# Second attention of a two-layer transformer block: the order of three pieces on TensorE within a pipeline step

## The chip, the cores and the metric

The kernel runs on one core of one Trainium2 chip, as one launch. The metric is the device time of that launch in microseconds (us). Engines are called by the profile's names: PE is TensorE, DVE is VectorE, ACT is ScalarE, POOL is GpSimd, SP is the queue that issues most DMAs.

## The reference, cut to what matters

Sixteen sequences of 128 tokens with 256 features go through two layers. Each layer is a cross-attention with a residual, and a feed-forward part with a residual. The change lies in the attention of the second layer:

```python
def _L1_xattn_ref(q, latent_kv, Wq, Wkv_expand, Wout):     # 16 heads of 16, context of 64 features
    qp = q @ Wq.T
    k, v = jnp.split(latent_kv @ Wkv_expand.T, 2, axis=-1)
    ...
    scores = jnp.einsum('bhqd,bhkd->bhqk', qh, kh) * inv_sqrt_d
    scores = jnp.where(causal, scores, jnp.finfo(scores.dtype).min)
    attn = jax.nn.softmax(scores, axis=-1)
    out = jnp.einsum('bhqk,bhkd->bhqd', attn, vh)
    return out.transpose(0, 2, 1, 3).reshape(b, sq, H) @ Wout.T
x = x + _L1_xattn_ref(_layernorm(x), ctx_512, L1_xattn_Wq, L1_xattn_Wkv_expand, L1_xattn_Wout)
x = x + _L1_ffn_ref(_layernorm(x), ...)                    # FP8-rounded activations and weights
```

## The kernel before, in words

The four parts run one after the other, each as a software pipeline written out by hand. All engines execute the same list of steps; in each step an engine runs its own list of functions, and each function works on the item that its lag gives. Semaphores alone tie the engines together, so what an engine issues in a step is done in that order, and a wait holds all that stands behind it on that engine.

The second attention has 64 items, four for each sequence; an item is four heads of one sequence. A group of the loop has 16 steps (four sequences), there are 4 groups, and the steps repeat every 8 (two sequences, here called a half). Group 0 is written out, groups 1 to 3 are a loop, and the steps after the last group drain the pipeline. A step of a half is called by its number modulo 8. TensorE's pieces, with their lag in steps and the names used below:

- **project** (steps 0, 1, 2): queries and keys of the next two sequences, through L453 to L455 (12 products a step) and L727.
- **scores3** (L745 the mask, L752 the products; even steps): the scores of two items, into two PSUM banks.
- **turn_weights** (L808, L814; group 0 only, 11 steps): transposes of feed-forward weights for the fourth part.
- **mix3**, lag 8 (L781, four products of 32 columns, shown as x8): values times the turned exponentials of an item, from the buffer probT3 into bank 5.
- **turn_back**, lag 9 (L795, steps 0 and 4): four transposes of the mixed sequence, into bank 7.
- **transpose3**, lag 6 (L766, every step): four 128x128 transposes of an item's exponentials, into the single bank 4.
- **project_out** (L824 at steps 1 and 5, L831 at steps 2 and 6): turns the normalised context and projects it.

The other engines, in the order of a step. DVE: **row_max3** (L1489), in group 0 **weights_lo** (L1535, L1537), **normalise3** (L1510, L1513; steps 0 and 4, after turn_back), **probs_out3** (L1500, which copies bank 4 into probT3), **add3** (L1527, after L831), **quantise_x** (L1554 to L1570, four parts in four steps). ACT: copies of project's results (L924), **exps3** (L1117), **mixed_out** (L924, steps 3 and 7: bank 5 into the buffer mixed), **ctx_out3** (L924, steps 1 and 5).

The waits on which the order bears, for step i:

- transpose3 of step i needs bank 4 free: DVE's copy of step i-1 (`t3_out`). Its exponentials are two steps old.
- mix3 of step i needs DVE's copy of step i-2. At steps 0 and 4 it starts a new sequence and also needs ACT's mixed_out of the step before (`m3_out`), since it overwrites bank 5. turn_back, at the same steps, needs that same mixed_out.
- DVE's copy of step i needs transpose3 of step i (`t3_mm`), and mix3 of step i (`o3_mm`), since probT3 has two buffers and that product reads the one which is overwritten.

Of the kernel before, what the change touches and what calls it, by code (L numbers as in the profile page):

```python
# [61 lines left out]
def build(nc, a, out):  # L62
    with ExitStack() as ctx:
# [164 lines left out]
        def bank(i):  # L228
            return ps[:, i, :]
# [63 lines left out]
        def wait(eng, s, v):  # L293

            if isinstance(v, int) and v <= 0:
                return
            eng.wait_ge(s, v)
# [21 lines left out]
        def stage(g, i, lag, steps, groups=NG):  # L319

            if isinstance(g, int):
                f = g * steps + i - lag
                if f < 0 or f >= groups * steps:
                    return None
                return f // steps, f % steps
            back = -((i - lag) // steps)
            return g - back, (i - lag) % steps
# [119 lines left out]
        def _(pe):  # L447
# [268 lines left out]
            def project(g, i):  # L716
                s = stage(g, i, 0, STEPS3, NG3)
                if s is None or i % 8 > 2:
                    return
                grp, u = s[0], i % 8  # L720
                half = 2 * grp + i // 8
                wait(pe, pj_out, 3 * half + u)
                tok = bass.ds(half * GT, GT)
                for ct in range(DC):
                    o = bank(6)[:, ct * GT:(ct + 1) * GT]
                    if u == 2:
                        last = mm(o, wkv1[:, ct * P:(ct + 1) * P], ctxT[:, tok])  # L727
                    else:
                        for c in range(DC):
                            last = mm3(o, wqm_hi[:, c, ct, u, :], wqm_lo[:, c, ct, u, :],  # L730
                                       xn_hi[:, c, tok], xn_lo[:, c, tok], c == 0, c == DC - 1)
                last.then_inc(pj_mm, 1)

            def scores3(g, i):
                s = stage(g, i, S3, STEPS3, NG3)
                if s is None or s[1] % ROWS3 != 0:
                    return
                grp, k = s
                f, half, b = STEPS3 * grp + k, 2 * grp + k // 8, k // 4 % 2
                banks = range(k % 4, k % 4 + ROWS3)  # L740
                if k % 8 == 0:
                    pe.wait_ge(pj_out, 3 * half + 3)
                wait(pe, s3_exp, f - 4 + ROWS3)
                for w in banks:
                    mm(bank(w), identb[:], mask[:].rearrange("p k l -> p (k l)"), start=True, stop=False)  # L745
                t = slice(b * P, (b + 1) * P)
                for ct in range(DC):
                    for e in range(2):
                        o = 2 * ct + e
                        for w in banks:  # L750
                            r = slice(32 * w, 32 * w + 32)
                            last = mm(bank(w)[:, o * P:(o + 1) * P], q3[r, k // 8, e, ct, t], k3[r, k // 8, ct, t],  # L752
                                      start=False, stop=(o == 3))
                            if o == 3:
                                last.then_inc(s3_mm, 1)

            def transpose3(g, i):
                s = stage(g, i, T3, STEPS3, NG3)
                if s is None:
                    return  # L760
                grp, k = s
                f = STEPS3 * grp + k
                pe.wait_ge(s3_exp, f + 1)
                wait(pe, t3_out, f)
                for o in range(4):
                    last = nc.tensor.transpose(bank(4)[:, o * P:(o + 1) * P], prob3[:, k % 4, o, :], ident[:])  # L766
                last.then_inc(t3_mm, 1)

            def mix3(g, i):
                s = stage(g, i, O3, STEPS3, NG3)  # L770
                if s is None:
                    return
                grp, k = s
                f, b, w = STEPS3 * grp + k, 4 * grp + k // 4, k % 4
                pe.wait_ge(t3_out, f + 1)
                if w == 0:
                    pe.wait_ge(vseq_ready, b + 1)
                    wait(pe, m3_out, b)
                for o in range(4):
                    h = 8 * (o // 2) + 2 * w + o % 2  # L780
                    last = mm(bank(5)[32 * o:32 * o + 32, w * P:(w + 1) * P], vseq[:, k // 4 % 2, h, :],  # L781
                              probT3[:, k % 2, o, :])
                last.then_inc(o3_mm, 1)

            def turn_back(g, i):
                s = stage(g, i, R3, STEPS3, NG3)
                if s is None or s[1] % 4 != 3:
                    return
                b = 4 * s[0] + s[1] // 4
                pe.wait_ge(m3_out, b + 1)  # L790
                wait(pe, y3_add, b)
                if isinstance(g, int):
                    pe.wait_ge(w4_lo, W_TURNS)
                for w in range(4):
                    last = nc.tensor.transpose(bank(7)[:, w * P:(w + 1) * P], mixed[:, w, :], ident[:])  # L795
                last.then_inc(r3_mm, 1)

            def turn_weights(g, i):
                if not isinstance(g, int) or g > 0 or i >= W_TURNS:
                    return  # L800
                pe.wait_ge(w4_quant, 1)
                wait(pe, w4_lo, i)
                if i < 4 * DC:
                    j, hc, part = i // 4, i // 2 % DC, i % 2
                    for k in range(4 * part, min(NF, 4 * part + 4)):
                        n = FCH[k][1]
                        o = (k - 4 * part) * P
                        last = nc.tensor.transpose(bank(7)[:, o:o + n], wgu_n[0:n, NF * j + k, hc * P:(hc + 1) * P],  # L808
                                                   ident[0:n, 0:n])
                else:  # L810
                    for q in range(2):
                        at, n = FCH[2 * (i - 4 * DC) + q]
                        for c in range(DC):
                            last = nc.tensor.transpose(bank(7)[0:n, q * D + c * P:q * D + (c + 1) * P],  # L814
                                                       wd_n[:, c, at:at + n], ident[:])
                last.then_inc(w4_mm, 1)

            def project_out(g, i):
                s = stage(g, i, U3, STEPS3, NG3)
                if s is not None and s[1] % 4 == 3:  # L820
                    b = 4 * s[0] + s[1] // 4
                    pe.wait_ge(o3_out, b + 1)
                    for c in range(DC):
                        last = nc.tensor.transpose(bank(7)[:, c * P:(c + 1) * P], ctx3[:, c * P:(c + 1) * P], ident[:])  # L824
                    last.then_inc(u3_mm, 1)
                s = stage(g, i, Y3, STEPS3, NG3)
                if s is not None and s[1] % 4 == 3:
                    b = 4 * s[0] + s[1] // 4
                    pe.wait_ge(u3_out, b + 1)
                    for c in range(DC):  # L830
                        last = mm(bank(7)[:, D:2 * D], ctx3T[:, c, :], wout1[:, c, :],  # L831
                                  start=(c == 0), stop=(c == DC - 1))
                    last.then_inc(y3_mm, 1)

            def body3(g, i):
                project(g, i)
                scores3(g, i)
                turn_weights(g, i)
                mix3(g, i)
                turn_back(g, i)  # L840
                transpose3(g, i)
                project_out(g, i)

            pipeline(pe, NG3, STEPS3, body3)


# [1054 lines left out]
```

## Time and profile before

| what | value |
|---|---|
| device time, median of 3 runs | 1071.51 us (1070.27 to 1076.61) |
| the profiled execution's own time | 1072.61 us |
| its span, first to last instruction | 1070.8 us |
| PE busy over the span | 966.1 us |
| mean granted TensorE clock over the span | 0.949 of full speed |
| second attention in that span | about 749 to 972 us |

The profiled execution is 1.1 us over the median. Times such as 842.26 are us from the start of its span.

### The profile page before, as it was taken

Reading aid. Unit: us, or ns where it says so; the run is one execution under the profiler, and the core shown is the slowest. Engines: PE = TensorE matmul, PEld = TensorE weight load, DVE = VectorE, ACT = ScalarE, POOL = GpSimd, SP = SyncE. Lnnn points to the kernel's source line nnn. Section 1 sums busy time; section 2 is a strip of 40 time slices with the busy share of each in tenths; the row PEclk is TensorE's granted clock in tenths of the full one; section 3 lists DMA queues with packets and bytes.
Section 4 is the critical chain, followed back from the end, with each engine's and each line's share of the span. In section 5 each row is a group of like instructions: output and inputs, shape, how many; then the busy total and the mean of one; then the engine's idle time right before and its main releaser. Section 6 shows DMA issues by size and latency. Waiting matters only on the chain.

```text
span 1070.8 us, 21388 instructions
## 1 busy us (share of the span) xinstructions
PE 966.1 (90%) x7492; PEld 804.1 (75%) x7492; DVE 709.1 (66%) x1438; ACT 453.2 (42%) x1365; POOL 395.5 (37%) x446
## 2 busy tenths in 40 slices
PE   3999999999999999996877999998689999977996
PEld 3888888888888888875766978796566666655885
DVE  5577675758585858564998343423348887887985
ACT  2634353434343434353531434443445555543553
POOL 3066464645464645433942434441001000101331
PEclk9899999999999999998987999996689999998998
DMA  9220000000000000001120000000000000000000
GB/s 378 66 114 2 1 1 0 0 0 0 0 0 0 0 0 0 0 1 53 31 54 1 1 1 0 0 0 0 1 2 2 1 0 0 0 2 0 21 20 40
DMA packets 5385, 21.14 MB, mean 20 GB/s; under 512 B 1849, under 2 KB 2113, under 8 KB 4385
## 3 DMA queue, kind: packets, MB, share of 16 engines
q1 hardware_dynamic: 4224, 18.51, 4.6%
q0 software_dynamic: 544, 1.44, 0.5%
q10 hardware_dynamic: 576, 0.66, 0.2%
q8 instruction: 24, 0.39, 0.2%
q14 instruction: 17, 0.13, 0.0%
HBM read 18.51 MB, written 2.10 MB: 19 GB/s over the span
## 4 chain that ended last, share of the span: by engine, by line
PE 53%; issue 18%; DVE 16%; POOL 5%; ACT 5%; DMA 1%; DVEq 0%; ACTq 0%; POOLq 0%
PE ps L453 7%; PE ps L455 5%; PE ps L454 5%; PE ps L588 5%; POOL hT_lo L1772 4%; PE ps L523 4%; PE ps L540 3%; PE ps L569 2%; PE ps L752 2%; PE ps L766 2%; DVE arena L1263 2%; PE ps L554 2%; PE ps L880 1%; DVE arena L1500 1%; PE ps L907 1%
## 5 line engine op out<-in xcount | busy, mean ns | idle before, releaser
L1691 POOL TENSOR_TENSOR arena<-arena 96x256 f32<-96x256 f32 x256 | 209.0, 836 | 215.6 <-DVE arena L1263 215.4
L948 ACT ACTIVATE arena<-ps,arena 128x128 f32<-128x128 f32 x256 | 90.6, 365 | 198.3 <-DVE arena L1273 186.7
L1262 DVE TENSOR_TENSOR arena<-ps,rope_c 96x512 f32<-96x512 f32 x128 | 87.8, 686 | 129.7 <-PE ps L455 129.5
L453 PE MATMUL ps<-xn_lo,wc_hi 128*96 (+1 forms) x512 | 154.1, 301 | 1.0 <-ACTq L316 0.9
L924 ACT ACTIVATE arena<-ps 128x256 f32<-128x256 f32 (+2 forms) x260 | 109.9, 480 | 101.8 <-PE ps L554 44.7
L455 PE MATMUL ps<-xn_hi,wc_hi 128*96 (+1 forms) x512 | 143.5, 280 | 0.0
L454 PE MATMUL ps<-xn_hi,wc_lo 128*96 (+1 forms) x512 | 143.1, 279 | 0.0
L1772 POOL TENSOR_TENSOR hT_lo<-arena,hT_hi 128x512 fp32r<-128x512 f32 x64 | 83.8, 1332 | 111.1 <-ACT hT_hi L1059 111.0
L1117 ACT ACTIVATE late<-ps,arena 128x128 f32<-128x128 f32 x256 | 73.2, 369 | 89.1 <-DVE arena L1489 89.1
L453 PEld LDWEIGHTS ps<-xn_lo,wc_hi 128*96 128x96 f32 x512 | 82.3, 161 | 29.0 <-issue 18.5
L1389 DVE SCALAR_TENSOR_TENSOR x<-ps,arena,x 128x256 f32 (+1 forms) x128 | 53.0, 475 | 73.1 <-PE ps L455 73.0
L1058 ACT ACTIVATE arena<-ps,arena 128x512 f32<-128x512 f32 x64 | 44.1, 689 | 118.9 <-PE ps L455 117.9
L1263 DVE TENSOR_TENSOR arena<-ps,rope_s 96x512 f32<-96x512 f32 x128 | 86.6, 677 | 0.0
L453 PE MATMUL ps<-fc_lo,hT_hi 128*128 128x256 f32 x256 | 74.5, 291 | 10.7 <-POOL hT_lo L1772 8.6
L454 PEld LDWEIGHTS ps<-xn_hi,wc_lo 128*96 128x96 f32 x512 | 82.7, 161 | 0.4
L455 PEld LDWEIGHTS ps<-xn_hi,wc_hi 128*96 128x96 f32 x512 | 82.8, 162 | 0.0
L1287 DVE TENSOR_TENSOR arena<-arena 128x512 f32<-128x512 f32 x64 | 77.5, 1210 | 2.2
L454 PE MATMUL ps<-fc_hi,hT_lo 128*128 128x256 f32 x256 | 73.9, 289 | 0.0
L455 PE MATMUL ps<-fc_hi,hT_hi 128*128 128x256 f32 x256 | 73.7, 288 | 0.0
L523 PE MATMUL ps<-arena,wqk 96*64 96x256 f32 x512 | 69.4, 386 | 0.0
L453 PE MATMUL ps<-xn_lo,fc_hi 128*128 (+1 forms) x128 | 54.9, 429 | 14.1 <-DVE fc_lo L1333 9.0
L1795 POOL TENSOR_TENSOR late<-late,epst 128x1 f32<-128x1 f32 x16 | 3.0, 191 | 165.0 <-DVE late L1555 165.0
(206 smaller groups left out, 2242.9 us busy)
## 6 DMA issues: line engine op xcount, KB each, us to landing
arena<-in_L_ffn_fc_w SPq DMA_DIRECT2D x2, 2048.0 KB, 9.9
x<-in_x SPq DMA_DIRECT2D x2, 1024.0 KB, 7.6
arena<-in_L_xattn_Wq SPq DMA_DIRECT2D x2, 1024.0 KB, 12.6
arena<-in_L_xattn_Wo SPq DMA_DIRECT2D x1, 2048.0 KB, 22.9
out_x<-x SPq DMA_DIRECT2D x4, 512.0 KB, 2.6
arena<-in_L_xattn_w_kc_q SPq DMA_DIRECT2D x2, 768.0 KB, 14.1
arena<-in_L_xattn_W_qr SPq DMA_DIRECT2D x1, 768.0 KB, 17.1
arena<-in_L_ffn_w_down SPq DMA_DIRECT2D x1, 704.0 KB, 4.2
```

What stands on the lines that cost most here:

```text
L453: mm(o, w_hi, m_lo, start=start, stop=False)
L454: mm(o, w_lo, m_hi, start=False, stop=False)
L455: return mm(o, w_hi, m_hi, start=False, stop=stop)
L523: last = mm(bank(BB)[64 * h:64 * h + 64, 0:GT], wqk[:, 2 * p + h, half, :], roped[:, p % 2, h, half * GT:(half + 1) * GT], start=(half == ...
L924: return nc.scalar.activation(o, i, ACT.Copy)
L948: last = nc.scalar.activation(prob[:, p % 4, k, :], bank(SB + k // 2)[:, (k % 2) * P:(k % 2 + 1) * P], ACT.Exp, bias=nmax[:, p % 2, k:k + ...
L1117: last = nc.scalar.activation(prob3[:, k % 4, o, :], bank(k % 4)[:, o * P:(o + 1) * P], ACT.Exp, bias=nmax3[:, k % 4, o:o + 1])
L1262: V.tensor_tensor(t1[:, h, :], q, rc, ALU.mult)
L1263: V.tensor_tensor(t2[:, h, :], q, rs, ALU.mult).then_inc(q_scaled, 1)
L1287: V.tensor_tensor(prob[:, p % 4], prob[:, p % 4], rinv[:, p % 2, :].unsqueeze(2).to_broadcast([P, 4, P]), ALU.mult).then_inc(p_norm, 1)
L1691: last = G.tensor_tensor(roped[:, p % 2, h, lo:lo + GT], t1[:, h, lo:lo + GT], t2[:, h, other:other + GT], ALU.add)
L1772: G.tensor_tensor(hT_lo[:, e % 2, m, :], hT[:, m, :], hT_hi[:, e % 2, m, :].bitcast(F32), ALU.subtract).then_inc(h_lo, 1)
```

## The change

In each step of the second attention, TensorE issues an item's four transposes before the mixing products and the turn back, rather than after them. Nothing is added or removed, and the other engines' lists are as they were.

```diff
--- before.py
+++ after.py
@@ -836,9 +836,9 @@
                 project(g, i)
                 scores3(g, i)
                 turn_weights(g, i)
+                transpose3(g, i)
                 mix3(g, i)
                 turn_back(g, i)
-                transpose3(g, i)
                 project_out(g, i)
 
             pipeline(pe, NG3, STEPS3, body3)
```

PE's rows at steps 4 and 5 of a half in the loop (in brackets the semaphores waited for; `m3_out` is ACT's mixed_out, `t3_out` DVE's copy, `o3_out` DVE's normalise3). Before:

```order
L752 MATMUL ps<-arena 128x128 x8
L777 REGISTER_ALU [waits t3_out]
L781 MATMUL ps<-arena,late 32x128 [waits m3_out,vseq_ready]
L781 MATMUL ps<-arena,late 32x128 x3
L795 MATMUL ps<-ident,late 128x128 [waits y3_add,m3_out]
L795 MATMUL ps<-ident,late 128x128 x3
L763 REGISTER_ALU
L766 MATMUL ps<-ident,late 128x128 [waits t3_out,s3_exp]
L766 MATMUL ps<-ident,late 128x128 x3
L781 MATMUL ps<-arena,late 32x128 [waits t3_out]
```

The same place after the change:

```order
L752 MATMUL ps<-arena 128x128 x8
L763 REGISTER_ALU
L766 MATMUL ps<-ident,late 128x128 [waits t3_out,s3_exp]
L766 MATMUL ps<-ident,late 128x128 x3
L777 REGISTER_ALU [waits t3_out]
L781 MATMUL ps<-arena,late 32x128 [waits m3_out,vseq_ready]
L781 MATMUL ps<-arena,late 32x128 x3
L795 MATMUL ps<-ident,late 128x128 [waits y3_add,m3_out]
L795 MATMUL ps<-ident,late 128x128 x3
L763 REGISTER_ALU
L766 MATMUL ps<-ident,late 128x128 [waits t3_out,s3_exp]
```

Step 4's transposes now stand between the scores and the wait for mixed_out, and step 5's come straight behind the turn back, with step 5's mixing products behind them.

PE's rows from step 7 of a half to the next half's step 0 (L453 to L455, the next half's project, follow where the piece ends). Before:

```order
L781 MATMUL ps<-arena,late 32x128 [waits t3_out]
L781 MATMUL ps<-arena,late 32x128 x3
L763 REGISTER_ALU
L766 MATMUL ps<-ident,late 128x128 [waits t3_out,s3_exp]
L766 MATMUL ps<-ident,late 128x128 x3
L297 ISA
```

After:

```order
L763 REGISTER_ALU
L766 MATMUL ps<-ident,late 128x128 [waits t3_out,s3_exp]
L766 MATMUL ps<-ident,late 128x128 x3
L781 MATMUL ps<-arena,late 32x128 [waits t3_out]
L781 MATMUL ps<-arena,late 32x128 x3
L297 ISA
```

The mixing products of step 7 now stand between the transposes, which wait for DVE's copy of step 6, and the project of the next half.

## Rows read from the trace of the kernel before

**Rows 1.** The page's busy us, share of the span and instructions by engine.
```profile
PE 966.1 (90%) x7492; PEld 804.1 (75%) x7492; DVE 709.1 (66%) x1438; ACT 453.2 (42%) x1365; POOL 395.5 (37%) x446
```

**Rows 2.** Stretches: us, busy and count of each engine, granted clock, DMA.
```profile
826.00:850.00 24.00, 21.58 (x226) 15.61 (x225) 19.82 (x55) 13.02 (x43) 2.22 (x6) 1.00 0.00 1
850.00:874.00 24.00, 22.34 (x216) 15.97 (x214) 18.91 (x52) 11.79 (x38) 2.21 (x6) 0.93 0.00 0
```

**Rows 3.** Chain of waits: start, us, what; half of 850 to 874 us.
```profile
849.76 0.63 PE ps L766 x4
...
861.24 0.88 PE ps L831 x4
...
863.34 0.70 DVE arena L1489
...
865.29 0.50 ACT late L924
```

**Rows 4.** Waits of 800 to 960 us: who for whom, total, times, longest.
```profile
PE ps L781 <- ACT late L924: 11.7, 8, 2.6
...
PE ps L766 <- DVE arena L1500: 4.4, 9, 0.8
```

**Rows 5.** Timeline, PE, step 7; brackets hold idle time ahead and its releaser.
```profile
849.11 0.43 PE L781 MATMUL ps<-arena,late 128*32 128x128 f32 x8
849.76 0.63 PE L766 MATMUL ps<-ident,late 128*128 128x128 f32 x4 [0.23 <-DVE arena L1500]
```

**Rows 6.** Timeline, PE and DVE, steps 0 and 1.
```profile
830.34 0.66 PE L795 MATMUL ps<-ident,late 128*128 128x128 f32 x4
...
830.84 0.60 PE L766 MATMUL ps<-ident,late 128*128 128x128 f32 x4
831.03 0.26 DVE L1510 RECIPROCAL arena<-ps 128x16 f32<-128x16 f32 x1 [0.26 <-PE ps L795]
...
831.73 0.68 DVE L1500 COPY arena<-ps 128x512 f32<-128x512 f32 x1
...
832.79 0.43 PE L781 MATMUL ps<-arena,late 128*32 128x128 f32 x8
```

**Rows 7.** Timeline, PE and DVE, steps 4 to 6.
```profile
842.26 0.43 PE L781 MATMUL ps<-arena,late 128*32 128x128 f32 x8 [1.28 <-ACT late L924]
...
842.62 0.66 PE L795 MATMUL ps<-ident,late 128*128 128x128 f32 x4
...
843.64 0.43 PE L781 MATMUL ps<-arena,late 128*32 128x128 f32 x8
844.01 0.68 DVE L1500 COPY arena<-ps 128x512 f32<-128x512 f32 x1
...
844.84 0.63 PE L766 MATMUL ps<-ident,late 128*128 128x128 f32 x4 [0.77 <-DVE arena L1500]
...
846.05 1.16 PE L752 MATMUL ps<-arena 32*128 32x128 f32 x16
...
848.34 0.68 DVE L1489 TENSOR_REDUCE arena<-ps 128x4 f32<-128x512 f32 x1
```

**Rows 8.** Timeline, PE, steps 11 to 13 of group 0.
```profile
792.77 0.63 PE L766 MATMUL ps<-ident,late 128*128 128x128 f32 x4 [2.05 <-DVE arena L1500]
...
796.67 1.06 PE L766 MATMUL ps<-ident,late 128*128 128x128 f32 x4
797.66 0.50 PE L781 MATMUL ps<-arena,late 128*32 128x128 f32 x8
798.60 0.63 PE L766 MATMUL ps<-ident,late 128*128 128x128 f32 x4 [0.45 <-DVE arena L1500]
```

**Rows 9.** Timeline, PE, last transposes and what follows them.
```profile
962.45 0.63 PE L766 MATMUL ps<-ident,late 128*128 128x128 f32 x4 [1.19 <-DVE arena L1500]
```

**Rows 10.** Timeline, PE, step 4 of two other halves.
```profile
818.94 0.42 PE L781 MATMUL ps<-arena,late 128*32 128x128 f32 x8 [1.35 <-ACT late L924]
...
865.92 0.51 PE L781 MATMUL ps<-arena,late 128*32 128x128 f32 x8 [1.35 <-ACT late L924]
```

## The prediction, before the result was known

> **What bounds the kernel now.** I read four views: the page, the stretches of the second attention, its chain of waits, and the timeline of single steps. Over the whole span PE is the busiest engine [rows 1], but in a half of 24 us neither PE (about 22 us) nor DVE (19 to 20 us) is busy throughout [rows 2]. The chain of waits shows why [rows 3]: it changes engine twice in each half. From the transposes of step 7 (849.76) to L831 of step 2 (861.24 to 862.1) it is PE's own work in a row. Then it goes through DVE (add3, then row_max3 of step 3 at 863.34) and ACT (exps3, then mixed_out at 865.29 to 865.8) back to PE's mixing products of step 4. Behind those come turn_back, DVE's normalise3 and copy of step 4, and from there DVE's own queue up to its copy of step 6, for which the next transposes of step 7 wait. So each half has a **PE stretch** of some 12 us (steps 7 to 2) and a **DVE stretch** of the same length (steps 3 to 6). A piece that is moved costs or saves time where it lies in the PE stretch or behind the wait that opens it. In the DVE stretch it has slack.
>
> The waits of PE at its moved pieces are of two kinds [rows 4]: mixing products for mixed_out (8 times, 11.7 us in all), and transposes for DVE's copy (9 times, 4.4 us). All others of the 54 steps in that window don't wait there.
>
> **The units.** The eight rows of mixing products take a slot of 0.36 us on PE (842.26 to 842.62), and turn_back and transposes together 1.02 us (842.62 to 843.64), so 0.5 us for four transposes [rows 7]. From the end of DVE's copy (844.01 + 0.68 = 844.69) to the transposes that wait for it (844.84) pass 0.15 us [rows 7].
>
> **Steps 7 and 0, the first term.** Before, the mixing products of step 7 run at 849.11, while DVE's copy of step 6 isn't done yet, and the transposes then still sit idle 0.23 us and start at 849.76 [rows 5]. They are free: the wait covers them. After the change they stand behind the transposes, and project and everything else in the PE stretch behind them. The transposes start at the same time, since DVE's copy sets it. So the PE stretch starts 0.36 us later. I count five such places, where step 7's transposes wait and project follows (826, 850, 874, 897 and 922 us): 5 x 0.36 = **1.8 us**. In the half before 803 us the transposes don't wait, and at 945 us no project follows and DVE is late anyway, so neither counts.
>
> **Steps 0 and 1, the second term.** In the PE stretch the step's pieces change places at no cost in PE's own time, but turn_back of step 0 now stands behind the transposes and ends 0.5 us later. DVE waits for it: its reciprocal starts at 831.03, after 0.26 us of idle time, and its copy at 831.73 [rows 6]. Both shift by 0.5, so the copy ends at 831.73 + 0.5 + 0.68 = 832.91 and step 1's transposes can start at 833.06. PE is at that point at 832.79, where the mixing products stand now [rows 6]. That is a new wait of 0.27 us, and the rest of the shift is covered by project's 12 products. Six halves have it (from 803 to 922 us): 6 x 0.27 = **1.6 us**. The bounds are 0 (DVE catches up, or the slot is the 0.36 of the mixing products) and 0.5 (no cover at all), so 0 to 3.0. DVE's shift itself goes no further, because it waits again for the scores of step 2.
>
> **Steps 4 to 6, no cost.** At step 4 PE is idle 1.28 us for mixed_out, then issues mixing products, turn_back, transposes and step 5's mixing products, and is idle 0.77 us again for DVE's copy of step 4 [rows 7]. After the change step 4's transposes fit into the first idle time: they need DVE's copy of step 3, which is done by 841.1, and end before 842.26. mixed_out, the mixing products and turn_back don't move, nor does DVE's copy, which is queued behind normalise3. So step 5's transposes still start at 844.84, and what was gained in the first idle time is only waited off in the second, which grows from 0.77 to some 1.5 us. Step 5's mixing products come behind them and push the scores of step 6 by 0.36 us, from 847.21 to 847.57 at their end. DVE gets to them at 848.34 [rows 7], so 0.77 us of slack is left. If that cover were gone the piece would cost 0.36 us in each half, 3 us in all.
>
> One rule of the Trainium skill bears on what stands behind a waiting transpose ("TensorE: Matmul & The Clock Gate", section "Step-by-step: what each phase is for"): the queue pulls weight loads ahead of running matmuls, but matmuls stay in program order. By it the mixing products can't slip past the waiting transposes, so the first term stands. The trace agrees: in the order of before they never start out of their turn, and their slot leaves no gap for loads (0.36 us, with the products themselves shown 0.43 us long [rows 7]). Could they pass, the first term and the 0.4 us at the end would be zero, and the sum 3.2 us.
>
> **DVE's copy, no cost.** It now waits for the step's mixing products, which come last, instead of for the transposes. Both pieces together take the same slot, so it is released at the same time where PE was busy. Where the transposes were held by the copy before it, it is released 0.36 us later; the loop from copy to copy is then 0.68 + 0.15 + 0.5 + 0.36 = 1.7 us, and a step takes 3 us.
>
> **Group 0, the third term.** Here the chain runs through PE at steps 11 to 15. Step 11's transposes wait 2.05 us for DVE [rows 8], and the mixing products of that step ran in that wait: +0.36. At step 12 turn_back now comes behind the transposes, which run at half clock there and take a slot of 0.99 us (796.67 to 797.66), of which I take 0.85, since DVE's copy no longer waits for them at its end: +0.85 on normalise3, the copy and step 13's transposes (798.60, they wait for it). Step 13's mixing products at 797.66 lost their cover too: +0.36. In sum **1.6 us**, between 0.7 (step 11 and step 13 alone) and 1.9. Steps 8 to 10 of this group wait for weights_lo in turn_weights, which doesn't move, and cover both pieces.
>
> **The end, the fourth term.** Behind the last transposes (962.45, held by DVE's copy) [rows 9] the normalised context is turned and projected, and the feed-forward part starts from there. The mixing products of that step slip in between: **0.4 us**.
>
> **The clock, no term but a spread.** The granted clock fell to half (2.4 to 1.2 GHz) in some halves and not in others. 24 us at a mean of 0.93 are 3.4 us at half clock, so at most 1.7 us of lost work in each [rows 2]; as part of it may lie in slack, I estimate 1 us. In each case PE had stood idle at step 4 just before, but the same 1.35 us of idle time stand at 818.94 with no fall and at 865.92 with one [rows 10], so the length alone doesn't settle it. Three halves of the steady part have a fall. After the change the first idle time is shorter (some 0.8 us, and 0.5 us of transposes in it) and the second longer (1.5 us in one piece). I take the number of falls as unchanged.
>
> **The sum.** 1.8 + 1.6 + 1.6 + 0.4 = 5.4 us. Against the profiled execution that is 1072.6 + 5.4 = 1078.0. That execution is 1.1 us over the median, so for a median I take 1071.5 + 5.4 = **1076.9**. One per cent is 10.7 us, about what a measurement of this kernel can tell from no change.
>
> **Rivals.**
> 1. *More clock falls, slower than before by over 1%.* The mechanism is the 1.5 us of idle time between turn_back and step 5's transposes. If the clock falls after it in each half, scores of step 6, its transposes and L831 run at half speed, the slack of 0.77 us is used up, and up to 1.7 us come on top in each of seven halves. With three present falls of about 1 us gone that is 1076.9 + 11.9 - 3 = 1086. It decides above four halves with the full price. For it: the idle time is longer than any that PE has at step 4 now. Against it: an idle time of 2.05 us stands in [rows 8] too, and PE is idle no longer in total. A milder form, falls at some stops with about 1 us each, gives 1080.
> 2. *Fewer falls.* The first idle time, ahead of which the falls stand now, is partly filled. If the three falls go, 3 us go with them: 1074, and with the second term at zero 1072.
> 3. *A real gain.* The transposes moved into the first idle time are off PE's path for good. It needs that step 5's transposes don't wait for DVE, which [rows 4] and [rows 7] speak against. Then 8 x 0.5 = 4 us are gained, and with fewer falls and none of the lost covers it is 1071.5 - 4 - 3 = 1064.
> 4. *The transposes wait in every step* and the mixing products lose their cover 62 times: 1071.5 + 62 x 0.36 = 1094. It would need DVE's copy to be late in each step, while 9 of 54 are [rows 4].
>
> **How the numbers follow.** Forecast as worked out (1074 to 1079): 0.6. Milder clock falls, 1079 to 1083: 0.12. Rival 1 in full: 0.08. Rival 2, 1070 to 1074: 0.13. Rival 3: 0.05. Rival 4: 0.02. The range 1070 to 1083 takes in all but the full rival 1, rival 3 and rival 4. Slower by over 1% (above 1082.2) are rival 1 and rival 4 and a tail of the milder form: 0.12. Faster by over 1% (below 1060.8) is only the far end of rival 3: 0.02. The rest, 0.86, is within 1%.
>
> **What the profile after would show.** The first term: in step 7 the mixing products behind the transposes, and project 0.36 us later behind the transposes than now. The second: step 1's transposes with an idle time of some 0.3 us for DVE's copy, and DVE's wait for turn_back in step 0 longer by 0.5 us. Steps 4 to 6: transposes inside the wait for mixed_out, which is split; an idle time of 1.5 us before step 5's transposes; row_max3 of step 6 not waiting. The chain of waits keeps its two stretches, and a half is 0.6 us longer. The forecast is wrong if row_max3 of step 6 waits for PE, if step 5's transposes start at once, or if the granted clock of the halves changes by more than one or two falls.

## The result and the profile after

The changed kernel takes 1100.05 us (median of 4 runs, 1094.52 to 1103.63), the kernel before 1072.68 us (median of 4) on the same chip. The ratio is 1.0238, 95% interval 1.0213 to 1.0263: **27 us slower**, where 5.4 us and no more than 1083 were forecast.

The profiled execution spans 1101.8 us against 1070.8. The page's busy times, to set beside [rows 1]:

```profile
PE 988.0 (90%) x7469; PEld 813.4 (74%) x7492; DVE 711.8 (65%) x1438; ACT 453.5 (41%) x1365; POOL 394.9 (36%) x446
```

The same work keeps PE busy 22 us longer. The stretches of the second attention (us, busy and count of PE, PEld, DVE, ACT, POOL, then the granted clock) say why; they answer to [rows 2]:

```profile
826.00:850.00 24.00, 21.32 (x168) 14.99 (x169) 15.39 (x42) 10.31 (x32) 1.10 (x3) 0.79 0.01 1
850.00:874.00 24.00, 21.30 (x208) 14.74 (x211) 19.07 (x51) 11.93 (x39) 2.22 (x6) 1.00 0.00 1
...
897.00:921.00 24.00, 21.40 (x188) 14.71 (x190) 16.42 (x43) 11.02 (x37) 2.21 (x6) 0.86 0.00 0
921.00:945.00 24.00, 21.18 (x178) 14.66 (x180) 17.45 (x49) 9.52 (x33) 1.66 (x5) 0.86 0.00 0
```

Before, the lowest of these was 0.93. The timeline of PE at steps 4 to 7 of one such half, which answers to [rows 7] and [rows 5]:

```profile
903.88 0.63 PE L766 MATMUL ps<-ident,late 128*128 128x128 f32 x4 [0.15 <-DVE arena L1500]
904.94 0.43 PE L781 MATMUL ps<-arena,late 128*32 128x128 f32 x8 [0.44 <-ACT late L924]
905.30 0.66 PE L795 MATMUL ps<-ident,late 128*128 128x128 f32 x4
907.52 0.63 PE L766 MATMUL ps<-ident,late 128*128 128x128 f32 x4 [1.56 <-DVE arena L1500]
908.08 0.42 PE L781 MATMUL ps<-arena,late 128*32 128x128 f32 x8
...
909.83 2.08 PE L752 MATMUL ps<-arena 32*128 32x128 f32 x16
911.84 1.11 PE L766 MATMUL ps<-ident,late 128*128 128x128 f32 x4
...
913.47 2.06 PE L831 MATMUL ps<-arena 128*128 128x256 f32 x4
915.34 0.62 PE L766 MATMUL ps<-ident,late 128*128 128x128 f32 x4
```

The moves are as drawn ahead of the result: step 4's transposes in the wait for mixed_out, and 1.56 us of idle time in one piece before step 5's. But then the scores take 2.08 us where [rows 7] have 1.16, and L831 takes 2.06 us (1.13 at full clock, in a row of a later kernel), for from 908.5 on the granted clock is half (PE's busy time alone, then the clock as third from last):

```profile
908.25:908.50 0.25, 0.25 (x9) 1.00 0.00 0
908.50:908.75 0.25, 0.25 (x3) 0.60 0.00 0
911.75:912.00 0.25, 0.25 (x3) 0.50 0.00 0
```

With that the 0.77 us of slack in step 6 are gone, and row_max3 of step 6 waits for PE, one of the prediction's own signs of being wrong:

```profile
911.94 0.69 DVE L1489 TENSOR_REDUCE arena<-ps 128x4 f32<-128x512 f32 x1 [0.84 <-PE ps L752]
```

From here on I measure a half from add3 of step 6 to the next one, as read off DVE's timeline. In the two profiled executions:

| part | before, us | after, us | more |
|---|---|---|---|
| to add3 of step 14 of group 0 | 802.82 | 809.93 | 7.1 |
| the six halves after it | 23.41, 23.31, 24.38, 23.30, 24.23, 23.92 | 28.00, 25.43, 24.67, 27.65, 27.50, 27.35 | 18.1 |
| from there to the end | 125.4 | 131.3 | 5.8 |

The six halves hold four falls of the clock, behind the idle times that end at 829.45, 907.52, 935.07 and 962.42: one stretch at half clock of 10.2 us, which runs on into the next half, and three of 6.8 us. Before, the same six halves hold three falls of 3.4 us each. So the number of falls hardly changed, and the time at half clock went from 10 to 31 us; in group 0 it went from 3.4 to 17 us.

The only one of the six without any time at half clock reads 24.67, already 1.4 us over before's 23.3. So two things are to be explained: more than 1 us per half at full clock, where 0.63 were forecast, and about 3 us more in most halves with the clock down.

### The profile page after: what moved, and what is told of

It is laid out like the page before. It is cut to its first block, busy times and chain, and to the rows that moved or that the text cites. A ratio compares the mean times of both kernels' runs of the same rounds, so it can differ in the third digit from the quotient of the medians.

```text
span 1101.8 us, 21365 instructions
## 1 busy us (share of the span) xinstructions
PE 988.0 (90%) x7469; PEld 813.4 (74%) x7492; DVE 711.8 (65%) x1438; ACT 453.5 (41%) x1365; POOL 394.9 (36%) x446
## 4 chain that ended last, share of the span: by engine, by line
PE 57%; issue 17%; DVE 14%; POOL 5%; ACT 5%; DMA 1%; ACTq 0%; DVEq 0%; POOLq 0%
PE ps L453 7%; PE ps L588 5%; PE ps L455 5%; PE ps L454 5%; POOL hT_lo L1772 4%; PE ps L523 4%; PE ps L752 3%; PE ps L540 3%; PE ps L766 3%; PE ps L569 2%; PE ps L831 2%; PE ps L781 2%; DVE arena L1263 2%; PE ps L554 2%; PE ps L880 1%
## 5 line engine op out<-in xcount | busy, mean ns | idle before, releaser
L453 PE MATMUL ps<-xn_lo,wc_hi 128*96 (+1 forms) x512 | 154.1, 301 | 1.0 <-ACTq L316 0.9
L455 PE MATMUL ps<-xn_hi,wc_hi 128*96 (+1 forms) x512 | 143.5, 280 | 0.0
L453 PEld LDWEIGHTS ps<-xn_lo,wc_hi 128*96 128x96 f32 x512 | 82.3, 161 | 29.0 <-issue 18.5
L453 PE MATMUL ps<-fc_lo,hT_hi 128*128 128x256 f32 x256 | 74.2, 290 | 9.8 <-POOL hT_lo L1772 9.8
L455 PEld LDWEIGHTS ps<-xn_hi,wc_hi 128*96 128x96 f32 x512 | 82.8, 162 | 0.0
L455 PE MATMUL ps<-fc_hi,hT_hi 128*128 128x256 f32 x256 | 73.5, 287 | 0.0
L453 PE MATMUL ps<-xn_lo,fc_hi 128*128 (+1 forms) x128 | 55.5, 434 | 15.3 <-DVE fc_lo L1333 10.2
```

What stands on the lines that cost most here:

```text
L453: mm(o, w_hi, m_lo, start=start, stop=False)
L455: return mm(o, w_hi, m_hi, start=False, stop=stop)
```

## The experiments

Twelve kernels, in four groups. All times are medians, with the ratio to the kernel before on the same chip. Not all ran on one chip, so two changed kernels are compared by their ratios. Halves and clocks are those of the one execution of each kernel that was traced. In all that have them, the "added products" multiply the mask with the identity into a PSUM bank whose contents nobody needs at that time; they change nothing of the result.

### The clock: added products in the idle time

```diff
+            def fill(g, i, n):                      # step 4 of each half
+                s = stage(g, i, R3, STEPS3, NG3)
+                if s is None or s[1] % 8 != 3:
+                    return
+                for _ in range(n):
+                    mm(bank(6), identb[:], mask[:].rearrange("p k l -> p (k l)"))
...
                 transpose3(g, i)
                 mix3(g, i)
                 turn_back(g, i)
+                fill(g, i, 4)
                 project_out(g, i)
```

**The changed order, four added products.** 

> The changed order, with four added products (mask against identity, 512 columns each, written to the idle bank 6 and read by nobody) behind turn_back at step 4 of each half, inside the 1.56 us for which TensorE then waits for VectorE's copy. They take about 0.9 us and fit into that wait at full clock. Clock theory (most of the 27 us come from stretches at half clock that begin just behind this wait): the stretches at half clock of the steady halves vanish, each half takes about 24.7 us by add3 of step 6, as the two halves of the changed kernel without such a stretch do (24.67), and the time falls from 1100 to 1080 to 1085 us. Order theory (the shifted pieces themselves cost the 27 us, and the clock is a by-product): no gain, 1098 to 1103 us.

Measured: 1082.26 us, ratio 1.0087 (1.0071 to 1.0104), as the clock theory said. TensorE has more to do, and the kernel is 18 us faster by the medians, 16 us by the ratios. The six halves read 24.64, 24.53, 24.68, 24.52, 24.68 and 24.55 us. Their stretch, with the clock third from last, and the wait that was 1.56 us:

```profile
804.00:951.00 147.00, 135.98 (x1301) 93.15 (x1317) 115.23 (x310) 72.56 (x232) 13.31 (x36) 1.00 0.00 1
```
```profile
846.40 0.81 PE L840 MATMUL ps<-mask,identb 128*128 128x512 bf16 x3
847.91 0.63 PE L766 MATMUL ps<-ident,late 128*128 128x128 f32 x4 [0.70 <-DVE arena L1508]
```

**The order of before, four added products** (`fill(g, i, 4)` ahead of mix3). 

> The order of before, with the same four added products ahead of the mixing products at step 4 of each half, inside the 1.28 us for which TensorE waits for ScalarE's mixed_out. Clock theory: the three stretches at half clock that begin there vanish (about 1 us each), every half takes 23.3 us, and the time is 2 to 4 us below before, 1068 to 1071 us. Order theory: within 1 us of before, since three short stretches cost nothing that counts. The difference to the changed order with its added products is then what the order costs at full clock: 10 us by the clock theory (7 halves of 1.4 us), 27 us by the order theory.

Measured: 1071.53 us, ratio 0.9979 (0.9967 to 0.9990). Halves of 23.43, 23.30, 23.61, 23.28, 23.61 and 23.28 us, mean 23.42, and none of them has time at half clock. The short stretches had cost 2.3 us (between 1.1 and 3.5), as the clock theory said; the median itself lies half a us above the stated 1068 to 1071. The two orders with added products differ by 1.08%, 11.6 us: this is what the order costs with the steady halves at full clock. The order theory, by which the pieces' order alone costs 27 us, is refuted.

**Two, and one, added products in the changed order.** 

> The changed order with two added products instead of four behind turn_back at step 4 (0.4 us of the 1.56 us). With four, all stretches at half clock of the steady halves went and the time was 1082. If the unbroken idle time of 1.56 us is what starts them, a remaining idle time of 1.1 us in one piece (the order of before had 1.28 and 0.77 us, and three short stretches) gives few of them: 1082 to 1088 us. If the amount of work on TensorE there counts and not the idle time in one piece, half of the 18 us is back: 1088 to 1094 us. If the four products helped in another way, by their mere presence, 1082 us.

Measured: 1091.82 us, ratio 1.0170 (1.0151 to 1.0189). That is above the range for the idle time in one piece (1082 to 1088), and by the time alone it is what the other reading said, half of the loss back (1088 to 1094). The trace shows no halving, though. The steady halves behave as with four (24.54 to 24.67 us, clock 1.00):

```profile
774.00:810.00 36.00, 30.67 (x215) 21.33 (x218) 14.81 (x27) 14.21 (x44) 0.43 (x1) 0.70 0.00 1
810.00:957.00 147.00, 133.34 (x1290) 92.00 (x1305) 115.31 (x310) 72.65 (x232) 13.30 (x36) 1.00 0.00 0
```

In this execution all of their falls are gone, and what is lost is lost outside them. Group 0's last add3 comes at 809.94, as in the changed kernel, and at 803.77 with four added products; half of these 6.2 us is there before the added products of step 12 can act, since step 11's transposes start at 792.46 and 789.38. The half behind the six, where the pipeline drains, is slower too (26.39 against 21.15 us). 

> The changed order with one added product behind turn_back at step 4; some 1.3 us of the wait for VectorE's copy stay in one piece. With none the steady halves had four stretches at half clock of over 6 us (27.5 us a half instead of 24.6), with two none. If it is the idle time in one piece, one product lies between: one to four of the halves with a stretch, 1092 to 1099 us. If any product at that place is enough, no stretch and 1082 to 1092 us, depending on group 0.

Measured: 1090.83 us, ratio 1.0162 (1.0143 to 1.0180), slightly under the range for some falls and inside the one for none. Halves 25.66, 24.51, 24.66, 26.03, 24.51, 24.52. The first one's time at half clock is the end of group 0's stretch. One fall starts in the six, behind a remaining idle time of 1.35 us:

```profile
903.41 0.88 PE L766 MATMUL ps<-ident,late 128*128 128x128 f32 x4 [1.35 <-DVE arena L1508]
```

So with the changed order the idle time left before step 5's transposes and the falls behind it go together: 1.56 us, four falls in six halves; 1.35 us, one in six; 1.13 or 0.70 us, none. This is one traced execution of each, and the added products also give PE more to do, so shorter idle time and more work are not told apart here. Against "any product is enough" stands the single fall at 903.4.

### Group 0

```diff
+                first = isinstance(g, int) and g == 0
+                if first:
+                    transpose3(g, i)
                 mix3(g, i)
                 turn_back(g, i)
-                transpose3(g, i)
+                if not first:
+                    transpose3(g, i)
```

> The changed order in group 0 only (steps 8 to 15, where all three pieces run), the order of before in the loop and in the last steps. My prediction's third term says 1.6 us more than before, 1074 us. The clock theory adds the longer stretch at half clock from step 11 on, seen in the changed kernel (17 us of it against 3.4 us): 5 to 8 us more than before, 1078 to 1081 us. The order theory, in proportion to the steps (8 of 62), gives 3.5 us.

Measured: 1080.62 us, ratio 1.0073 (1.0056 to 1.0090), 7.8 us: within the clock theory's 5 to 8. The clock of its group 0 and of before's:

```profile
774.00:807.00 33.00, 28.00 (x205) 20.04 (x207) 12.86 (x23) 13.06 (x41) 0.43 (x1) 0.71 0.01 1
```
```profile
774.00:803.00 29.00, 25.77 (x220) 18.68 (x220) 14.60 (x27) 13.37 (x42) 0.43 (x1) 0.82 0.01 1
```

Summed over small stretches, 17 us from step 11 on are at half clock, against 3.4 before. The next one shows whether group 0 and the halves lose their clock each for itself (the edit shortened, in words where it is long):

```diff
+                if group 0 and 3 <= i <= 7:         # ahead of turn_weights, into bank 5
+                    three added products
+                if group 0 and i == 11:             # ahead of transpose3, into bank 6
+                    pe.wait_ge(pj_out, 6)
+                    five added products
                 transpose3(g, i)
                 mix3(g, i)
                 turn_back(g, i)
```

> The changed order with added products in group 0 only (three ahead of turn_weights in steps 3 to 7, five ahead of the transposes of step 11), none at step 4. Group 0 of the changed kernel lost 6 to 7 us to the stretch at half clock from step 11 on. If group 0 and the steady halves lose their clock independently, this gives back group 0's part and what turn_weights lost before: 1100 less 7 to 13, 1087 to 1093 us, with the steady halves as long as in the changed kernel (four of 27 to 28 us). If the steady halves' stretches are carried over from group 0, they go too and it is below 1085 us.

Measured: 1088.63 us, ratio 1.0147 (1.0130 to 1.0164). Group 0 is at full clock and its last add3 comes at 796.97, 13 us earlier. The halves are nearly as uneven as in the changed kernel (26.14, 24.37, 28.14, 25.42, 24.67, 27.67): three falls instead of four, and 4 us less over the six.

```profile
764.00:797.00 33.00, 27.40 (x253) 18.64 (x254) 17.02 (x31) 16.83 (x53) 0.42 (x1) 1.00 0.00 1
797.00:953.00 156.00, 141.62 (x1296) 96.79 (x1296) 116.12 (x310) 73.56 (x234) 13.32 (x36) 0.93 0.00 1
```

So the halves lose their clock without group 0's stretch too; that the one has no effect at all on the other isn't shown. With group 0 at full clock the third term can be estimated: from step 11's transposes (786.36) to that add3 it is 10.6 us here. In the order of before with the same products (below) it is 9.8 us, of which the four added products of step 12 take 0.97 in turn_back's way. That makes 1.7 us more, against the 1.6 forecast. By the same measure (17.5 us in the changed kernel, 10.1 before) group 0's clock costs 6.9 us after the change and 1.2 before.

### The parts of the order, at full clock

Only one `first = ...` changes, in the order of before with its four added products (the third kernel has none).

**Step 7 alone.** 

> The order of before with its four added products (so the clock stays up in the steady halves), and transposes first at step 7 of each half only. This is my first term alone: the mixing products lose their cover and each half with a following project grows by 0.36 us, from 23.28 to 23.64 us by add3 of step 6, the whole by 1.8 us to about 1073.5 us. If a piece behind the mixing products also takes a longer slot (the changed kernel's timeline suggests 0.15 to 0.2 us more for what follows them), the half reads 23.7 to 23.8 us.

Measured: 1072.88 us, ratio 0.9989 (0.9974 to 1.0004), against 0.9979 without the edit. Halves 23.67, then 23.85 to 23.94, mean 23.85: +0.43 us. The first term had 0.36 at five places, 1.8 us; the six halves take 2.6 us more.

**Steps 0 to 2 alone.** 

> The order of before with its four added products, and transposes first at steps 0, 1 and 2 of each half only. By my prediction only the new wait of step 1 costs, 0.27 us, so a half reads 23.55 us and the whole 1.6 us more, 1073 us. By the rival that came from the changed kernel's timeline (what follows the mixing products takes a slot 0.15 to 0.2 us longer, three times here), a half reads 24.0 to 24.2 us and the whole 5 to 6 us more, 1077 us. With step 7's 0.36 us the second gives the 1.2 us per half by which the changed order at full clock is longer; the first leaves half of it open.

Measured: 1077.42 us, ratio 1.0027 (1.0016 to 1.0038). Halves 24.18, 23.96, 24.40, 23.97, 24.39, 23.96, mean 24.14: **+0.72 us where the prediction has 0.27**. The rival named in the expectation (longer slots) holds. The two parts give 1.15 us, and both filled orders differ by 1.18 (24.60 against 23.42). Its timeline at steps 1 and 2, and at the start of step 3:

```profile
862.52 0.63 PE L766 MATMUL ps<-ident,late 128*128 128x128 f32 x4 [0.24 <-DVE arena L1512]
...
866.49 0.66 PE L766 MATMUL ps<-ident,late 128*128 128x128 f32 x4
867.08 0.42 PE L781 MATMUL ps<-arena,late 128*32 128x128 f32 x8
867.44 1.13 PE L831 MATMUL ps<-arena 128*128 128x256 f32 x4
868.50 0.43 PE L781 MATMUL ps<-arena,late 128*32 128x128 f32 x8
```

The new wait of step 1 is there, 0.24 us for 0.27. The rest, some 0.5 us in three steps, are slots, the time from the start of one piece to the start of the next. Two of them grow: the four transposes between the scores and the mixing products take 0.59 us (866.49 to 867.08), and L831 directly behind the mixing products takes 1.06 us until the next piece. With the transposes between the mixing products and L831 the two take 0.50 and 0.95, here in the fastest kernel (back_first, below):

```profile
830.50 0.66 PE L766 MATMUL ps<-ident,late 128*128 128x128 f32 x4
831.00 1.03 PE L831 MATMUL ps<-arena 128*128 128x256 f32 x4
831.95 0.32 PE L781 MATMUL ps<-arena,late 128*32 128x128 f32 x4
```

**Step 4 alone.** 

> Transposes ahead of mixing products and turn back at step 4 of each half only, the order of before at all other steps. The transposes go into the wait for mixed_out, and step 5's mixing products still stand ahead of step 5's transposes. Clock theory: TensorE's idle time before step 5's transposes is 1.2 us instead of 0.77 and that before the mixing products 0.5 us instead of 1.28; no idle time is as long as the 1.56 us of the changed kernel, so the time is that of before or up to 3 us less, 1068 to 1074 us. Order theory: also no loss, since the stretch that starts at step 7 isn't touched. If it is above 1080 us, the wait need not be 1.56 us long.

Measured: 1080.10 us, ratio 1.0058 (1.0041 to 1.0075). The expectation missed, and "no cost" at step 4 did not: the four halves without time at half clock read 23.28, 23.60, 23.33 and 23.29 us, where the order of before with added products has 23.30, 23.61, 23.61 and 23.28. Most of the 6 us is the clock. In group 0 a stretch of 17 us begins with step 11's transposes (792), ahead of the only step of group 0 that differs (step 12), so why it is longer than before's 3.4 us stays open. And one half of 26.12 us has a fall of 6.8 us right behind this idle time:

```profile
897.34 0.73 PE L766 MATMUL ps<-ident,late 128*128 128x128 f32 x4 [1.21 <-DVE arena L1504]
```

Its 1.21 us are less than the 1.28 and 1.35 us of the order of before, behind which the stretches were short. The expectation said what a time above 1080 would mean: the wait need not be 1.56 us long. The trace bears that out.

### turn_back first, and the fastest version

```diff
-                mix3(g, i)
                 turn_back(g, i)
+                mix3(g, i)
                 transpose3(g, i)
```

> The order of before with turn_back ahead of the mixing products and nothing else. VectorE waits for turn_back behind mixed_out, so a half is 0.3 us shorter: 2 us off, 1071 to 1073 us beside a before of 1073 to 1074. If what follows turn_back now (mixing products, then transposes) is late for VectorE's copy, no gain. A loss would have to come from the clock, since the idle time before step 5's transposes changes from 0.77 to 0.4 us and the one before turn_back stays 1.28 us; I expect none.

Measured: 1080.67 us (10 runs, 1071.22 to 1087.40), ratio 1.0051 (1.0022 to 1.0080): a miss. The same instructions gave two executions at 1071.2 and 1071.5 us with a mean granted clock of 0.951, as expected, and seven of 1079.6 to 1084.8 us with 0.934 to 0.942 (the tenth, at 1087.4, is not in the ratio). So the falls also depend on something that differs from one execution to the next, and which no run here isolates. In the traced one (1084.77 us), two halves without a fall read 23.38 and 23.23, but two others over 27. In the first of those the clock falls at turn_back, behind an idle time about as long as the one that the order of before has there:

```profile
864.97 1.16 PE L752 MATMUL ps<-arena 32*128 32x128 f32 x16
867.39 0.69 PE L795 MATMUL ps<-ident,late 128*128 128x128 f32 x4 [1.26 <-ACT late L924]
868.01 0.66 PE L781 MATMUL ps<-arena,late 128*32 128x128 f32 x8
868.60 1.12 PE L766 MATMUL ps<-ident,late 128*128 128x128 f32 x4
```

With the clock kept up the same idea pays (in words again where the edit is long):

```diff
+                if i % 8 == 4:
+                    transpose3(g, i)
+                    fill(g, i, 2)
                 turn_back(g, i)
                 mix3(g, i)
+                if i % 8 == 4:
+                    fill(g, i, 2)
+                five added products at step 11, three at steps 3 to 7 of group 0, as above
-                transpose3(g, i)
+                if i % 8 != 4:
+                    transpose3(g, i)
```

> A version that the runs point to: turn_back ahead of the mixing products in each step, transposes last except at step 4, where they stand first; two added products behind them and two behind the mixing products at step 4; in group 0 three added products ahead of turn_weights in steps 3 to 7, and five ahead of the transposes of step 11. turn_back is what VectorE waits for behind mixed_out, so normalise3 and VectorE's copy of step 4 come 0.36 us earlier in each of 8 halves: 3 us less than the order of before with its added products (1071.5), 1068.5 us. If group 0 then stays at full clock, 3 to 8 us more go: 1061 to 1066 us. If VectorE's own queue sets the pace from step 4 on and something else ends last, no more than 1071 us is kept, and if the added products stand in group 0's way at half clock, it is slower than 1072 us.

Measured: **1064.30 us, ratio 0.9913 (0.9895 to 0.9931)**, faster than both kernels. Halves 23.13, 22.99, 23.32, 22.99, 23.37, 23.01; group 0's last add3 at 796.48. 

> The order of before with the added products at step 4 and those in group 0. It splits the fastest version so far (1064.3): if that one's gain over 1071.5 comes from group 0's clock (add3 of group 0's last sequence came 7 us earlier), this reads 1065 to 1067 us and turn_back first is worth 1 to 3 us; if it comes from turn_back first, this reads 1070 to 1072 us.

Measured: 1067.28 us, ratio 0.9950 (0.9931 to 0.9969), halves of 23.42 us on average. So of the gain of 0.87% over before, 0.50% comes with the added products in the order of before. The rest, 0.37% or 4 us with intervals that touch, comes with turn_back first together with step 4's transposes ahead of it and the added products in other places; no run parts these. In the traces the six halves are 0.3 us shorter each.

## Why the prediction was wrong, step by step

**The step that failed** is "The clock, no term but a spread": the sum had nothing for it, on the ground that the number of falls stays and that each one loses at most 1.7 us. The number nearly did stay, four falls in the six halves for three. Their length did not: from three times 3.4 us to 10.2 us and three times 6.8 us, and in group 0 from 3.4 to 17 us. Added products in the idle time before step 5's transposes gave back 1.5% of the time (ratio 1.0238 to 1.0087), some 16 of the 26 us that the ratio stands for. In the traces the falls of the six halves cost 13.0 us with the changed order (160.6 against 147.6 with four added products) and 2.0 us before (142.5 against 140.5).

**The reason given for it** was that PE is idle no longer in total. At step 4 that held: 1.28 + 0.77 us before, 0.15 + 0.44 + 1.56 us after. But how the idle time is placed mattered, and the sum did not ask that. The other argument against falls, the 2.05 us of idle time in [rows 8], was misread: the same rows show step 12's transposes at half clock behind it (1.06 us instead of 0.63).

**Rival 1 had the mechanism**, with a chance of 0.08 for its full form and a price of 1086, and **it was under-priced too.** The cap of 1.7 us came from the 3.4 us at half clock of [rows 2]. But the stretch that starts at 908.5 lasts 6.8 us, and its half costs 3.0 us more than one at full clock (27.65 against 24.67). And it priced only the steady halves: group 0's clock costs 5.7 us more than before, where the third term stands at the clock of before.

**"The step's pieces change places at no cost in PE's own time"** failed by 0.5 us per half. The second term was 0.72 instead of 0.27 us per half: its wait was right (0.24 us) and the longer slots were left out, since those of [rows 6] and [rows 7] belong to the old order.

**What held**, or nearly. The new wait at step 1; no cost at step 4 at full clock; the third term at full clock (an estimate of 1.7 for 1.6 us). The first term was 2.6 us over the six halves for 1.8. Steps 7 and 0 to 2 together give 1.15 of the 1.18 us per half by which the orders with added products differ, so steps 3, 5 and 6 cost next to nothing at full clock. With the slots, the forecast's sum is 5.4 + 6 x 0.5 = 8.4 us, beside 11.6 by the ratios of these two. Their traced executions differ by just 8.4 us: 7.1 in the six halves, 0.1 up to group 0's last add3, 1.2 behind the halves. That the sums agree is partly luck, as group 0's clock differs between the two. The traced execution of the changed order was its fastest, and where the others lost 2.1 to 4.5 us more isn't known. Rivals 2 to 4 didn't occur.

**The rule on program order** held: no mixing products passed a waiting transpose in the timelines shown here.

**What stays open** is what starts a fall and how long it lasts. With the changed order, less idle time before step 5's transposes went with fewer falls, but length alone doesn't decide: 1.56 us had none behind it at 858.33 and 883.00 in the changed kernel, 1.35 us had none at 818.94 in the kernel before [rows 10], 1.26 us had a stretch of 10 us behind it with turn_back first, and 1.21 us one of 6.8 us with step 4 alone. Nor do the instructions alone, as turn_back first shows. What else matters (which pieces ran, where in the half, and what the clock had done before) wasn't tried.

## What to carry to other kernels

Where some halves of a loop have a fall of TensorE's clock and others have none, the next change may bring more falls or longer ones. Then a reorder must also be judged by how it gathers or splits idle time, and the granted clock gets a term with both signs, not a spread; the length of the falls seen so far is no cap for it. A few useless products in a known wait are a cheap test of this, and can be worth keeping: here 0.5% alone.

## What the runs showed of the hardware

- The clock fell behind idle times of 1.21 to 1.56 us in some halves and not in others, and stayed at half for 3.4 to 17 us once it had fallen.
- The same kernel (turn_back first) gave executions from 1071.2 to 1084.8 us, at mean granted clocks from 0.951 down to 0.934.
- A piece with full-width stationary operands took longer directly behind the products of 32 columns: 1.06 against 0.95 us for the four products of L831. Four transposes took 0.59 us between the scores and such products, and 0.50 between such products and L831.
- In group 0 the clock alone was worth 6.9 us in the changed order: from step 11's transposes to the last add3, 17.5 us with a stretch of 17 us at half clock and 10.6 us at full clock.
